# Five weight tiles a step, an earlier token load, and a second product nine slots behind the first

## The chip, the cores and the metric

The kernel runs on all 8 cores of one Trainium2 chip; each core takes 2 of 16 sequences and works alone; all cores get the same weights. The metric is the device time of the slowest core, the median over several executions. The profile is of one execution, taken on its slowest core (core 4).

## The reference

For 16 sequences of 2048 tokens with 1024 features:

```python
q, k, v = X @ Wq.T + bq, X @ Wk.T + bk, X @ Wv.T + bv
s = q @ k.T / 32                    # per sequence; entries with key j > query i are -inf
x = layernorm(X + softmax(s, axis=-2) @ v)      # softmax over the QUERY axis
# feed-forward, bit-linear: activations to 8 bit by their row maximum, weights to -1, 0, 1
h = quant8(x) @ ternary(w1).T                   # 1024 -> 4096
h = silu(depthwise_conv3(h, over tokens) + conv_b)
out = layernorm(x + quant8(h) @ ternary(w2).T)  # 4096 -> 1024
```

`quant8` scales each token by 127 over its largest magnitude and rounds; `ternary` scales the whole matrix by its mean magnitude, rounds and clips. So the weights can be ternarised only when the whole matrix has been read once.

## The kernel before

Each core runs five programs written out by hand (TensorE, VectorE, ScalarE, GpSimd, and SyncE, "SP", which issues most DMAs). They are ordered among themselves by semaphores only; each engine, and each DMA-issuing queue, works strictly in its own order.

**Attention, steps I = 0 to 31** (`NR` = 32 rows of 128 tokens, `NT` = 16 a sequence). Wq and Wk are first multiplied together (`GM`), so that scores are X GM X'. In step I TensorE does two query products (`u_product(2I+8)` and the next, 8 matmuls of 128x512 each, banks B6 and B7 in turn, evicted by ScalarE into `UT`), then the value product of row I (`v_product`, L455), the weighted sum of row I-1 (`values`, L516), and the scores of row I+1 (`scores`, L491). In the last four steps there is no query product. In step 30 `first_token` (L527) adds 256 matmuls of one column. VectorE in step I takes the maximum over the scores of row I (`row_bias`), ternarises two weight tiles (L873), adds the value bias and scales the values, takes the row maximum of row I-2 and quantises it, ternarises two more tiles, and adds the residual of row I-1 with its statistics (`residual_stats`, L826, L832). ScalarE evicts the query products, does the exponentials, normalises row I-2 (L1170), and rounds four weight tiles (L1196, from step 16 on; in steps 0 to 15 absolute sums are taken). GpSimd computes the reciprocal deviation and stores the normalised row to DRAM (`s_xln`) and its quantised form (`s_xq`).

**Weights.** 128 tile loads of 128x1024 (512 KB), four a step by SP: 64 for the mean magnitudes (steps 0 to 15), then 64 to be ternarised into `W1q` and `W2q` (steps 16 to 31). They pass through four staging buffers, `STA` or for the last 16 `STB`; the load of tile w waits until tile w-4 is done with. Behind the four tiles of a step SP loads the input row of the step (`load_x(I)`, L332), which waits until row I-2 has been stored.

**The seam.** After step 31 SP issues `load_tokens(0)`: a transposing DMA of 512 quantised tokens into `F_xq[0]` (L385) and the token scales into `F_m1`. It waits for the last value product, since `F_xq` lies over `WvT`. `F_hs`, `F_y` and others lie over `UT`. `load_tokens(1)` follows it.

**Feed-forward, slots n = 0 to 255 and on** (8 chunks of 512 tokens, 32 blocks of 128 hidden features each). In slot n = 32c + s TensorE does `w1_group(n)` (L628, 8 matmuls) and, from slot 32 + `LAG` on, one `w2_step` (L696, 8 matmuls) of a chunk before. `LAG` is 11. VectorE in slot n: `dequant(n)` (L949), running maximum and minimum of block n-2 (L984, L986; chunk 0 uses transposes instead, L639, L965), `right_tap(n-1)` (L958), `quantise` (L1042) for the second product two slots ahead, and in some slots a residual half (L1056) or statistics (L1065, L1073) of the output rows, at places counted from `LAG`. ScalarE: centre tap (L1231), left scale (L1239), SiLU of block n-1 (L1251), the cast back to bf16 (L1260). GpSimd adds the left tap (L1405) and carries edges between chunks (L1391, L1397). `w1_group(n)` waits for `dequant(n-3)`, `w2_step` for its cast.

**The scale chain.** When the 32 blocks of chunk c are through, the token scale is found. In slots 32(c+1) + r: r = 1 VectorE merges maximum and minimum into `F_A` (L994); r = 3 TensorE transposes (`max_transposes`, L650); r = 4 VectorE reduces (`token_max`, L1006); r = 5 `token_scales` (F_clip L1012, F_rec L1017, F_diag L1021, F_osc L1028); r = 7 TensorE spreads them (`spread_scales`, L658); r = 8 ScalarE copies them out (`copy_scales`, L1267); r = 9 the first `quantise` of chunk c; r = 11 its `w2_step`. Chunk 0 has slots of its own: maximum and scales both in slot 35, spread and copy in slot 38.

## Time and profile before

| what | value |
|---|---|
| time, median of 3 executions | 1499.6 us (1498.48 to 1503.32) |
| the profiled execution | 1502.62 us, its longest span 1501.1 us (core 4) |
| spans of cores 0 to 7 | 1485.2, 1498.8, 1481.7, 1493.0, 1501.1, 1490.9, 1490.7, 1488.3 us |
| busy: TensorE, VectorE, ScalarE, GpSimd | 95%, 77%, 64%, 42% |
| chain that ended last, by engine | PE 74%, DMA 7%, DVE 7%, issue 5%, ACT 3%, POOL 3% |
| bytes moved | 170.30 MB, mean 113 GB/s |

PE is TensorE, DVE VectorE, ACT ScalarE, POOL GpSimd, SPq SyncE's queue. A row of the timeline gives the start, the duration, the engine, the line and operation, output and inputs, the count of merged instructions, and in square brackets the idle time ahead with what ended it. Matmuls overlap: a group of eight lasts 1.89 us in such a row and the next one starts 1.73 us after it. The idle time of an engine that isn't on the path that sets the end costs nothing.

### The profile page before, as it was taken

How to read it: one execution, taken by the hardware profiler on the slowest of the kernel's cores; microseconds unless marked ns; L12 is line 12 of the kernel's file. 1: busy time of each engine (PE TensorE's matmuls, PEld its weight loads, DVE VectorE, ACT ScalarE, POOL GpSimd, SP SyncE). 2: the span in 40 equal slices, each digit the busy share in tenths (PEclk: the TensorE clock that was granted, in tenths of full speed). 3: DMA queues.
4: the chain of work that ended last, by engine and by line, in shares of the span. 5: the costliest groups of instructions: out<-in, count | busy, mean ns of one | idle time of the engine just before them, and what ended most of it. 6: DMA issues, size and time to landing. Idle time of an engine off the chain costs nothing.

```text
span 1501.1 us, 29069 instructions; the slowest of 8 cores (1481.7 to 1501.1 us)
## 1 busy us (share of the span) xinstructions
PE 1423.5 (95%) x7248; PEld 664.1 (44%) x7350; DVE 1158.0 (77%) x2057; ACT 955.5 (64%) x1428; POOL 637.2 (42%) x1068
## 2 busy tenths in 40 slices
PE   6899999999999969979999999999999999999996
PEld 2444444444444534434444444444444444444444
DVE  1047767738877857889899898899899998898853
ACT  0225444427765547977777777777777777777642
POOL 7001122201112225676656665566556665555311
PEclk9899999999999989999999999999999999999998
DMA  9976788846777782011030030030030030010111
GB/s 126 170 197 203 242 274 261 262 142 213 265 268 233 265 225 62 4 34 51 29 86 35 29 92 29 30 92 30 29 92 29 30 92 29 36 51 29 57 71 43
DMA packets 83670, 170.30 MB, mean 113 GB/s; under 512 B 39040, under 2 KB 41376, under 8 KB 83504
## 3 DMA queue, kind: packets, MB, share of 16 engines
q1 hardware_dynamic: 67056, 128.57, 27.1%
q0 software_dynamic: 16448, 39.87, 11.2%
q8 instruction: 61, 1.00, 0.3%
q14 instruction: 105, 0.86, 0.2%
HBM read 132.72 MB, written 41.96 MB: 116 GB/s over the span
## 4 chain that ended last, share of the span: by engine, by line
PE 74%; DMA 7%; DVE 7%; issue 5%; ACT 3%; POOL 3%; SPq 0%; DVEq 0%; POOLq 0%; ACTq 0%
PE scores L696 25%; PE bank L628 22%; PE scores L491 6%; PE bank L516 6%; PE bank L467 6%; PE bank L455 6%; DMA STA<-w2t 3%; POOL F_y L1405 2%; DVE F_y L958 2%; DMA STA<-w1t 1%; DMA WqB<-wq 1%; ACT F_z L1239 1%; ACT F_g L1251 1%; DMA F_xq<-s_xq 1%; DVE F_u L1042 1%
## 5 line engine op out<-in xcount | busy, mean ns | idle before, releaser
L628 PE MATMUL bank<-F_xq,W1q 128*128 128x512 bf16 (+1 forms) x1982 | 479.9, 381 | 15.0 <-DMA F_xq<-s_xq 10.3
L696 PE MATMUL scores<-W2q,F_g 128*128 128x512 fp8e4 x1984 | 463.8, 379 | 7.4 <-ACT F_g L1260 7.4
L1405 POOL TENSOR_TENSOR F_y<-F_y,F_z 128x512 f32<-128x512 f32 (+1 forms) x256 | 344.1, 1344 | 255.7 <-ACT F_z L1239 254.1
L628 PEld LDWEIGHTS bank<-F_xq,W1q 128*128 128x128 fp8e4 x2048 | 199.3, 98 | 250.8 <-issue 23.2
L696 PEld LDWEIGHTS scores<-W2q,F_g 128*128 128x128 bf16 x1984 | 193.5, 98 | 243.2 <-issue 11.6
L1231 ACT ACTIVATE F_y<-F_hs,cols 128x512 f32<-128x512 f32 x256 | 184.3, 720 | 153.3 <-DVE F_hs L949 133.3
L949 DVE TENSOR_TENSOR F_hs<-bank,F_m 128x512 f32<-128x512 f32 (+1 forms) x256 | 175.1, 684 | 66.3 <-PE bank L628 50.9
L1251 ACT ACTIVATE F_g<-F_y,cols 128x512 bf16<-128x512 f32 x256 | 184.0, 719 | 28.2 <-DVE F_y L958 26.3
L958 DVE SCALAR_TENSOR_TENSOR F_y<-F_hs,cols,F_y 128x512 f32<-128x512 f32 (+1 forms) x256 | 191.6, 749 | 9.4 <-POOL F_y L1405 8.9
L1042 DVE TENSOR_TENSOR F_u<-F_g,F_sbc 128x512 int8<-128x512 bf16 x256 | 190.7, 749 | 2.1 <-ACT F_sbc L1267 2.1
L1260 ACT CAST F_g<-F_u 128x512 bf16<-128x512 int8 x256 | 154.5, 605 | 46.6 <-DVE F_u L1042 46.2
L1239 ACT ACTIVATE F_z<-F_hs,cols 128x512 f32<-128x512 f32 x256 | 180.9, 707 | 0.0
L491 PE MATMUL scores<-XT,UT 128*128 128x512 bf16 (+3 forms) x640 | 128.5, 354 | 0.7 <-issue 0.5
L455 PE MATMUL bank<-WvT,XT 128*128 128x512 bf16 x481 | 111.2, 383 | 9.6 <-ACT UT L1152 8.3
L467 PE MATMUL bank<-XT,GM 128*128 128x512 bf16 x512 | 118.4, 386 | 1.7 <-DVE keyb L790 1.5
L1152 ACT ACTIVATE UT<-bank,cvec 128x512 bf16<-128x512 f32 x64 | 43.3, 686 | 118.0 <-PE bank L467 118.0
L984 DVE TENSOR_TENSOR F_Mx<-F_Mx,F_g 128x512 bf16<-128x512 bf16 x210 | 106.7, 508 | 5.7 <-ACT F_g L1251 5.6
L1345 POOL TENSOR_SCALAR ve<-mv 128x1 f32<-128x1 f32 x32 | 8.1, 252 | 228.7 <-DVE mv L837 228.7
L1397 POOL COPY carries<-F_hs 128x2 f32<-128x2 f32 x224 | 71.2, 318 | 70.0 <-DVE F_hs L949 66.6
L986 DVE TENSOR_TENSOR F_Mn<-F_Mn,F_g 128x512 bf16<-128x512 bf16 x210 | 89.5, 426 | 0.0
L491 PEld LDWEIGHTS scores<-XT,UT 128*128 128x128 bf16 x640 | 60.1, 99 | 62.1 <-issue 5.8
L455 PEld LDWEIGHTS bank<-WvT,XT 128*128 128x128 bf16 x512 | 50.0, 99 | 69.4 <-issue 11.9
(137 smaller groups left out, 1446.1 us busy)
## 6 DMA issues: line engine op xcount, KB each, us to landing
STA<-w1t SPq DMA_DIRECT2D x64, 512.0 KB, 6.3
STA<-w2t SPq DMA_DIRECT2D x48, 512.0 KB, 7.3
XS<-x SPq DMA_DIRECT2D x32, 512.0 KB, 4.6
s_xln<-XS POOLq DMA_DIRECT2D x32, 512.0 KB, 5.4
F_xt<-s_xln SPq DMA_DIRECT2D x32, 512.0 KB, 3.4
out<-F_xt SPq DMA_DIRECT2D x31, 512.0 KB, 2.6
XT<-xt POOLq DMA_DIRECT2D x32, 256.0 KB, 16.6
s_xq<-XQ POOLq DMA_DIRECT2D x32, 256.0 KB, 5.4
```

Of the source, the lines that this page charges most:

```text
L455: mm = pe.matmul(out=B[6 + h][:], lhsT=XT[:, t, e8, :], rhs=WvT[:, e8, h * 512:(h + 1) * 512], start=(e8 == 0), stop=(e8 == ECH - 1))
L467: mm = pe.matmul(out=B[6 + i % 2][:], lhsT=GM[:, e8, f * 128:(f + 1) * 128], rhs=XT[:, 4 * g:4 * g + 4, e8, :], start=(e8 == 0), stop=(e8 ...
L491: mm = pe.matmul(out=B[ci][:, 0:n * 128], lhsT=UT[g // 4 % 2][:, f, t % 4 * 128: (t % 4 + 1) * 128], rhs=XT[:, a:a + n, f, :], start=(f == ...
L628: mm = pe.matmul(out=B[4 + (n + 2) % 3][:, 0:w], lhsT=W1q[:, e8, s * 128:(s + 1) * 128], rhs=F_xq[c % 2][:, e8, 512 - w:512], start=(e8 == ...
L696: mm = pe.matmul(out=B[2 * (j % 2) + h][:], lhsT=F_g[:, grow(c, cs), t * 128:(t + 1) * 128], rhs=W2q[:, cs, h * 512:(h + 1) * 512], start= ...
L949: dve.tensor_tensor(out=F_hs[n % 3][:, 2:2 + w], in0=B[4 + (n + 2) % 3][:, 0:w], in1=F_m1[c % 2][:, 0:w], op=ALU.mult).then_inc(hs_done, 1)
L958: dve.scalar_tensor_tensor(out=y, in0=F_hs[n % 3][:, 2:2 + z], scalar=w2c[:, s:s + 1], in1=y, op0=ALU.mult, op1=ALU.add).then_inc(tap2_don ...
L1042: dve.tensor_tensor(out=F_u8[q % 3][:], in0=F_g[:, r:r + 4, t0:t0 + 128], in1=F_sbc[c % 2][:, t0:t0 + 128].unsqueeze(1) .to_broadcast([128 ...
L1231: act.activation(out=F_y[n % 3][:], in_=F_hs[n % 3][:, 1:513], func=AF.Identity, scale=w1c[:, s:s + 1]).then_inc(tap1_done, 1)
L1239: act.activation(out=F_z[n % 2][:], in_=F_hs[n % 3][:, 0:512], func=AF.Identity, scale=w0c[:, s:s + 1]).then_inc(z_done, 1)
L1251: act.activation(out=F_g[:, grow(c, s), :], in_=F_y[n % 3][:], func=AF.Silu, bias=cbc[:, s:s + 1], scale=1.0).then_inc(g_done, 1)
L1405: pool.tensor_tensor(out=y, in0=y, in1=F_z[n % 2][:, a:512], op=ALU.add).then_inc(tap0_done, 1)
```

## The change

- **Tiles.** Steps 17 to 24 take five weight tiles, steps 16 and 25 to 29 four, steps 30 and 31 none. Staging has four more buffers, `STC`, over the first half of `W2q`'s place, given up one by one as tiles 96 and on are written there; a tile goes to the buffer whose last use is longest past. VectorE ternarises all but the last two of a step's tiles at the step's end, the last two in the next step.
- **Query products.** Step 24 has four (56 to 59), step 25 four (60 to 63), and steps 26 and 27 none. Within a step a further product waits for the eviction of the one two before.
- **Tokens.** `F_xq` and the group with `F_hs` change places, so `F_xq[0]` lies over `UT[0]`. `load_tokens(0)` stands in step 30 ahead of that step's row load and waits for the scores of row 27; `load_tokens(1)` waits for those of row 31. GpSimd's first edge copy waits for the last value product.
- **Scale chain.** Transposes at r = 2, maximum and scales at r = 3, spread at r = 5, copy at r = 6, for chunk 0 too (its transposes excepted): its spread moves from slot 38 to 37, its maximum, scales and copy stay.
- **`LAG` is 9**: quantise at r = 7, second product at r = 9; residual halves and statistics of output rows move forward by two slots with it.

```diff
+    STC = [mem.at(R1B + 4096 * i, f"STC{i}", [128, E], F32) for i in range(4)]
...
-    foff = RU
+    foff = RWV
...
-    foff = RWV
+    foff = RU
     F_xq = [F_(f"F_xq{i}", [128, ECH, 512], BF16) for i in range(2)]
...
+    def staging_for(w):
+
+        first_free = 8 if w < 64 else min(8, 4 + max(0, (w - 94) // 4 + 1))
+        return list(range(4)) + list(range(first_free, 8))
+
+    staging, earlier, uses = {}, {}, {}
+    last_use = {k: None for k in range(8)}
+    for w in range(128):
+        k = min(staging_for(w), key=lambda i: -1 if last_use[i] is None else last_use[i])
+        staging[w], earlier[w] = k, last_use[k]
+        uses[w] = 1 + (uses[last_use[k]] if last_use[k] is not None else 0)
+        last_use[k] = w
+    staged = [uses[last_use[4 + k]] for k in range(NXT)]
...
     def weight_tile(w):
 
-        return (STB if w >= 112 else STA)[w % 4]
+        k = staging[w]
+        return STB[k] if w >= 112 else STA[k] if k < 4 else STC[k - 4]
+
+    def weight_tiles(I):
+
+        if I < NT:
+            return list(range(4 * I, 4 * I + 4))
+        a = 64 + 4 * (I - NT) + min(max(I - NT - 1, 0), 8)
+        b = 64 + 4 * (I - NT + 1) + min(max(I - NT, 0), 8)
+        return list(range(min(a, 128), min(b, 128)))
+
+    def query_products(I):
+
+        i = 2 * I + 8
+        if I < NR - 8:
+            return [i, i + 1]
+        return {NR - 8: list(range(i, i + 4)), NR - 7: list(range(i + 2, i + 6))}.get(I, [])
...
-    LAG = 11
+    LAG = 9
...
         def load_weights(w):
-            if w < 4:
+            p = earlier[w]
+            if p is None:
                 sp.wait_ge(g_mm, 16)
                 sp.wait_ge(cw_mm, 1)
-            elif w - 4 >= 64:
-                sp.wait_ge(wtern_done, w - 4 - 63)
-            elif w % 2:
-                sp.wait_ge(absum_act, (w - 4) // 2 + 1)
+            elif p >= 64:
+                sp.wait_ge(wtern_done, p - 63)
+            elif p % 2:
+                sp.wait_ge(absum_act, p // 2 + 1)
             else:
-                sp.wait_ge(absum_dve, (w - 4) // 2 + 1)
+                sp.wait_ge(absum_dve, p // 2 + 1)
             if w == 112:
                 sp.wait_ge(u_mm, 64)
             sp.dma_start(out=weight_tile(w)[:], in_=weight_src(w)
-                         ).then_inc(wst_in[w % 4], 16)
+                         ).then_inc(wst_in[staging[w]], 16)
...
+        def load_tokens(c):
+            par = c % 2
+            w = 512 if c < NC - 1 else 511
+            t0 = 512 * c + 1
+            r0 = t0 + w - 512
+            if c < 2:
+                sp.wait_ge(s_mm, (NR - 4, NR)[c])
+            else:
+                sp.wait_ge(w1_mm, HCH * (c - 1))
+                sp.wait_ge(hs_done, HCH * (c - 1))
+            for p in range(2):
+                sp.wait_ge(xq_stored[p], 16 * min(2 * c + 3 - p, NT))
+            sp.wait_ge(m1_stored, 16 if c < 3 else 32)
+            sp.dma_start_transpose(out=F_xq[par][:], in_=s_xq[r0:r0 + 512, :]
+                                   ).then_inc(xq_in[par], 16)
+            sp.dma_start(out=F_m1[par][:, 0:w],
+                         in_=s_m1[t0:t0 + w].partition_broadcast(128)
+                         ).then_inc(m1_in[par], 16)
+
         for I in range(NR):
-            for k in range(4):
-                load_weights(4 * I + k)
+            for w in weight_tiles(I):
+                load_weights(w)
+            if I == NR - 2:
+                load_tokens(0)
...
-        load_tokens(0)
         load_tokens(1)
...
             for h in range(2):
-                pe.wait_ge(u_done, min(2 * g + 9 + h, 64))
+                pe.wait_ge(u_done, (max(query_products(g)) if query_products(g) else 63) + h)
...
-            if I < NR - 4:
+            if query_products(I):
                 if I >= 1:
                     pe.wait_ge(v_done, 2 * I)
-                u_product(2 * I + 8)
+                u_product(query_products(I)[0])
...
-                u_product(2 * I + 9)
+                for i in query_products(I)[1:]:
+                    pe.wait_ge(u_done, i - 1)
+                    u_product(i)
...
-            c = scales_at(n, 3)
+            c = scales_at(n, 2)
             if c:
                 max_transposes(c)
-            c = scales_at(n, 7)
-            if c:
+            c = scales_at(n, 5)
+            if c is not None:
                 spread_scales(c)
-            if n == HCH + 6:
-                spread_scales(0)
...
             elif I > NT:
-                ternarise(4 * I - 2)
-                ternarise(4 * I - 1)
+                for w in weight_tiles(I - 1)[-2:]:
+                    ternarise(w)
...
             if NT <= I < NR:
-                ternarise(4 * I)
-                ternarise(4 * I + 1)
+                for w in weight_tiles(I)[:-2]:
+                    ternarise(w)
...
-            if n == HCH + 3:
-                token_max(0)
-                token_scales(0)
-            c = scales_at(n, 4)
-            if c:
+            c = scales_at(n, 3)
+            if c is not None:
                 token_max(c)
-            c = scales_at(n, 5)
-            if c:
                 token_scales(c)
...
             if I < NR - 4:
-                u_evac(2 * I + 8)
-                u_evac(2 * I + 9)
+                for i in query_products(I):
+                    u_evac(i)
...
             elif I < NR:
-                round_weights(4 * I)
-                round_weights(4 * I + 1)
+                for w in weight_tiles(I)[:2]:
+                    round_weights(w)
...
             elif I < NR:
-                round_weights(4 * I + 2)
-                round_weights(4 * I + 3)
+                for w in weight_tiles(I)[2:]:
+                    round_weights(w)
...
-            c = scales_at(n, 8)
-            if c:
+            c = scales_at(n, 6)
+            if c is not None:
                 copy_scales(c)
-            if n == HCH + 6:
-                copy_scales(0)
...
-        pool.wait_ge(s_mm, NR)
+        pool.wait_ge(v_mm, 2 * NR)
```

## Rows read from the trace of the kernel before

**Rows 1.** Cores: span, mean granted clock.

```profile
core 4: 1501.1 us, clock 0.980
...
core 6: 1490.7 us, clock 0.985
```

**Rows 2.** Busy time by stretch: length, PE, PEld, DVE, ACT, POOL; PEclk, DMA, GB/s.

```profile
367.20:381.00 13.80, 13.75 (x71) 6.54 (x71) 11.45 (x20) 10.04 (x12) 2.97 (x7) 1.00 0.77 267
...
512.90:526.00 13.10, 11.51 (x282) 9.36 (x283) 9.36 (x18) 7.21 (x9) 2.10 (x4) 0.78 0.88 287
...
552.60:562.80 10.20, 0.00 (x0) 0.00 (x0) 3.78 (x9) 2.53 (x3) 1.88 (x7) 0.76 1.13 221
...
800.00:900.00 100.00, 99.53 (x457) 45.42 (x464) 91.44 (x164) 77.01 (x123) 61.76 (x99) 1.00 0.19 56
```

**Rows 3.** Timeline of core 4, 539 to 580: start, us, engine, line, operation.

```profile
545.51 7.07 PE L516 MATMUL bank<-XT,A_P 128*128 128x512 bf16 x31 [0.69 <-DVE XS L826]
...
547.03 7.36 SPq L385 DMA_TRANSPOSE F_xq<-s_xq  x1
...
562.85 11.37 PE L628 MATMUL bank<-F_xq,W1q 128*128 128x512 bf16 x39 [10.27 <-DMA F_xq<-s_xq]
...
567.44 0.72 ACT L1231 ACTIVATE F_y<-F_hs,cols 128x512 f32<-128x512 f32 x1 [10.51 <-DVE F_hs L949]
```

**Rows 4.** Timeline of core 6, 541 to 564.

```profile
552.60 8.79 PE L628 MATMUL bank<-F_xq,W1q 128*128 128x512 bf16 x40 [1.45 <-DMA F_xq<-s_xq]
...
557.47 0.72 ACT L1231 ACTIVATE F_y<-F_hs,cols 128x512 f32<-128x512 f32 x1 [1.97 <-POOL F_hs L1391]
```

**Rows 5.** Core 6, line 696: ns min/median/max, first and last start.

```profile
L696 PE MATMUL scores<-W2q,F_g x1984: 376/379/631, 655.3 to 1462.8; 128*128 128x512 fp8e4 x199
```

**Rows 6.** Timeline of core 4, 640 to 710 (slots 38 to 43).

```profile
649.37 1.41 PE L658 MATMUL bank<-F_diag,full 128*128 128x512 f32 x2 [2.29 <-DVE F_diag L1021]
...
658.29 0.74 DVE L958 SCALAR_TENSOR_TENSOR F_y<-F_hs,cols,F_y 128x512 f32<-128x512 f32 x1
...
664.17 0.68 DVE L1042 TENSOR_TENSOR F_u<-F_g,F_sbc 128x512 int8<-128x512 bf16 x1
...
665.73 1.89 PE L696 MATMUL scores<-W2q,F_g 128*128 128x512 fp8e4 x8 [4.05 <-ACT F_g L1260]
```

**Rows 7.** Timeline of core 4, 740 to 775 (first chunk boundary).

```profile
746.37 0.69 DVE L994 SCALAR_TENSOR_TENSOR F_A<-F_Mn,F_Mx 128x512 bf16<-128x512 bf16 x1
...
749.59 1.89 PE L628 MATMUL bank<-F_xq,W1q 128*128 128x512 bf16 x8
...
762.07 1.38 POOL L1405 TENSOR_TENSOR F_y<-F_y,F_z 128x512 f32<-128x512 f32 x1 [0.97 <-ACT F_z L1239]
...
762.24 1.24 DVE L1012 TENSOR_SCALAR F_clip<-F_amax 128x4 f32<-128x4 f32 x1
...
765.35 0.67 DVE L949 TENSOR_TENSOR F_hs<-bank,F_m 128x512 f32<-128x512 f32 x1
...
768.08 0.60 ACT L1260 CAST F_g<-F_u 128x512 bf16<-128x512 int8 x1
...
768.47 0.68 DVE L949 TENSOR_TENSOR F_hs<-bank,F_m 128x512 f32<-128x512 f32 x1
...
769.66 1.89 PE L696 MATMUL scores<-W2q,F_g 128*128 128x512 fp8e4 x8
```

**Rows 8.** Core 4, line 1012: ns min/median/max, first and last start.

```profile
L1012 DVE TENSOR_SCALAR F_clip<-F_amax x8: 165/1238/1247, 647.2 to 1421.2; 128x4 f32<-128x4 f32 x8
```

**Rows 9.** Timeline of core 4, 480 to 575 (steps 28 and 29).

```profile
504.25 1.28 DVE L826 TENSOR_TENSOR XS<-bank,XS 128x512 f32<-128x512 f32 x2
...
507.53 5.78 PE L516 MATMUL bank<-XT,A_P 128*128 128x512 bf16 x26
...
518.11 1.28 DVE L826 TENSOR_TENSOR XS<-bank,XS 128x512 f32<-128x512 f32 x2
```

**Rows 10.** Timeline of ScalarE, core 4, 380 to 392.

```profile
388.20 0.69 ACT L1152 ACTIVATE UT<-bank,cvec 128x512 bf16<-128x512 f32 x1 [0.28 <-PE bank L467]
```

More of the change, by code:

```diff
@@ L148, in build_program @@
     XQ8 = mem.at(RQ + 4096, "XQ8", [128, E], I8)
-    NWS = 128
     STA = [mem.at(R1B + 16384 + 4096 * i, f"STA{i}", [128, E], F32) for i in range(4)]
+    STC = [mem.at(R1B + 4096 * i, f"STC{i}", [128, E], F32) for i in range(4)]
     STB = [mem.at(RG + 4096 * i, f"STB{i}", [128, E], F32) for i in range(4)]
@@ L170, in build_program @@
     F_Mx = F_("F_Mx", [128, 512], BF16)
-    assert foff <= RG
+    assert foff <= RS
     foff = RG
@@ L244, in build_program @@
     m1_stored = signal("m1_stored")
-    wst_in = signals("wst_in", 4); absum_dve = signal("absum_dve")
+    tile_in = signals("tile_in", NXT)
+    wst_in = signals("wst_in", 4) + tile_in; absum_dve = signal("absum_dve")
     absum_act = signal("absum_act"); wsum_done = signal("wsum_done")
@@ L268, in build_program @@
     w2_mm = signal("w2_mm")
-    xt_in = signals("xt_in", NXT); res_done = signal("res_done")
+    res_done = signal("res_done")
     bst_done = signal("bst_done"); mv_done = signal("mv_done")
@@ L370, in sync_program @@
                              ).then_inc(m10_in, 16)
-        def load_tokens(c):
-            par = c % 2
-            w = 512 if c < NC - 1 else 511
-            t0 = 512 * c + 1
-            r0 = t0 + w - 512
-            if c == 0:
-                sp.wait_ge(v_mm, 2 * NR)
-            if c >= 2:
-                sp.wait_ge(w1_mm, HCH * (c - 1))
-                sp.wait_ge(hs_done, HCH * (c - 1))
-            for p in range(2):
-                sp.wait_ge(xq_stored[p], 16 * min(2 * c + 3 - p, NT))
-            sp.wait_ge(m1_stored, 16 if c < 3 else 32)
-            sp.dma_start_transpose(out=F_xq[par][:], in_=s_xq[r0:r0 + 512, :]
-                                   ).then_inc(xq_in[par], 16)
-            sp.dma_start(out=F_m1[par][:, 0:w],
-                         in_=s_m1[t0:t0 + w].partition_broadcast(128)
-                         ).then_inc(m1_in[par], 16)
         def load_residual(j):
@@ L394, in load_residual @@
             sp.dma_start(out=F_xt[j % NXT][:], in_=s_xln[j * 128:(j + 1) * 128, :]
-                         ).then_inc(xt_in[j % NXT], 16)
+                         ).then_inc(tile_in[j % NXT], 16)
         def store_last():
@@ L863, in absum @@
         def absum(w):
-            dve.wait_ge(wst_in[w % 4], 16 * (w // 4 + 1))
+            dve.wait_ge(wst_in[staging[w]], 16 * uses[w])
             dve.tensor_reduce(out=absums[:, w:w + 1], in_=weight_tile(w)[:],
@@ L1054, in residual @@
             dve.wait_ge(osc_done, c + 1)
-            dve.wait_ge(xt_in[j % NXT], 16 * (j // NXT + 1))
+            dve.wait_ge(tile_in[j % NXT], 16 * (j // NXT + 1 + staged[j % NXT]))
             dve.scalar_tensor_tensor(out=xt[:, cols], in0=B[2 * (j % 2) + h][:],
@@ L1081, in last_rows @@
             dve.wait_ge(osc_done, c + 1)
-            dve.wait_ge(xt_in[j % NXT], 16 * (j // NXT + 1))
+            dve.wait_ge(tile_in[j % NXT], 16 * (j // NXT + 1 + staged[j % NXT]))
             for q in range(4):
@@ L1186, in absum @@
         def absum(w):
-            act.wait_ge(wst_in[w % 4], 16 * (w // 4 + 1))
+            act.wait_ge(wst_in[staging[w]], 16 * uses[w])
             act.activation(out=weight_tile(w)[:], in_=weight_tile(w)[:],
@@ L1193, in round_weights @@
             col = 3 if w < 96 else 2
-            act.wait_ge(wst_in[w % 4], 16 * (w // 4 + 1))
+            act.wait_ge(wst_in[staging[w]], 16 * uses[w])
             act.wait_ge(mwb_done, 1)
```

## The prediction

> **What bounds the kernel now.** I read the spans of the cores first, then the busy table by stage, the timeline at the seam between the two halves, the same seam on another core, and last the slots and steps that the edit moves.
>
> The time is that of the slowest core, core 4, with core 6 10.4 us behind it [rows 1]. By stage TensorE is the bound almost everywhere [rows 2]: 13.75 of 13.80 us busy in an attention step of the second sequence, 99.5 of 100 us in the feed-forward part. The exception is 552.6 to 562.8, where it does nothing. There the first matmul of the feed-forward waits 10.27 us for F_xq, whose transposing load SP issued only at 547.03, because it stood behind the last row load and the wait for the last value product [rows 3]. The second exception is the head of the feed-forward (slots 0 to 43), where only the first product runs: it ends when the second product starts at 665.73, after TensorE had waited 4.05 us for the cast [rows 6]. From there to the last rows TensorE is full, so a microsecond won before 665.7 is won for the kernel, and an idle one after it is lost.
>
> **The change, part by part.** Terms are for core 4's profiled execution, 1502.6 us, which is 3.0 us above the median shown; I carry the difference over to the median of 1499.6.
>
> *Tokens loaded in step 30.* The load now waits for scores of row 27 and sits on SP ahead of the row load of step 30. Its issue holds SP for 7.36 us, its landing took 15.6 us (547.03 to 562.6) [rows 3]. Issued some two steps (20 us or more) sooner it lands well ahead of its use. Behind it on SP stands the row load of step 30, which in any case waits for the store of an earlier row in that step, so the 7.36 us lie beside a wait. What is late next is the chain of the last row: norm, quantise, residual, statistics, GpSimd's scalars, and only then GpSimd's first edge copy. Core 6 shows this case, as its tokens came almost in time: the last attention matmul ended at 551.15 (552.60 less 1.45) and the first centre tap started at 557.47, 6.3 us later [rows 4]. On core 4 the attention ended at 552.58 (545.51 + 7.07) and the centre tap began at 567.44, 14.9 us later [rows 3]. Gain: 14.9 − 6.3 = 8.5 us; it isn't 10.3, because 1.8 us of the wait lie beside that chain.
>
> The 39 first-product matmuls after the wait took 11.37 us on core 4 at a granted clock that had been 0.76 (partly the 1.2 GHz level) in the idle stretch [rows 2, 3]. From the first centre tap to the first second-product matmul core 4 needed 665.73 − 567.44 = 98.3 us, core 6 655.3 − 557.47 = 97.8 [rows 3 to 6]. So the low clock costs 0.5 us, as ScalarE and VectorE set the pace there. Gain 0.5. The Trainium skill's page "TensorE: Matmul & The Clock Gate", Part 1, says that the array's default is the throttled state and only activity releases it; were TensorE the bound behind the wait, a dozen matmuls at half rate would give back some 2.6 us and not 0.5, and the sum would be 2 us better. The comparison of the two cores speaks for 0.5.
>
> *No weight tiles in steps 30 and 31.* This frees VectorE of two pairs of ternarisations and ScalarE of eight roundings. TensorE waited 0.69 us for VectorE ahead of the last values [rows 3], which goes; the statistics of row 30 come perhaps 0.4 us sooner. Gain 1.1, between 0.5 and 1.8.
>
> *Second product 9 slots behind the first, scale chain forward.* The quantise of (chunk 0, k 0) moves from slot 41 to slot 39, behind the right tap of slot 38 at 658.29. Right tap to next operation is 0.66, quantise to second product 665.73 − 664.17 = 1.56, so it starts near 660.5 instead of 665.7: 5.2 us sooner [rows 6]. But TensorE then has two more groups of the first product before it (3.45 us), since everything after is TensorE-bound; 1.75 us remain. The spread matmul, now at slot 37, waits for the same F_diag as before (649.37 after 2.29 us of waiting [rows 6]), so TensorE reaches it one group earlier and waits 2.3 us longer; the group behind it then ends about when VectorE wants it. I charge 0.2 (0 to 0.5). Gain 1.5.
>
> *Five tiles in steps 17 to 24.* A tile costs ScalarE 1.15 us, VectorE 0.69 and 512 KB of load. In a step of 13.8 us VectorE had 11.45 us of work, ScalarE 10.04, the queues 267 GB/s [rows 2]: they stay below the step, at 12.1, 11.2 and about 305. In the tightest step ScalarE reached the first query eviction 0.28 us ahead of TensorE [rows 10]. But it had waited for tiles, and eight staging buffers relax that. Cost 0 to 1 us, taken as 0.2. The doubled query products in steps 24 and 25 pull six products of 1.73 us forward and leave TensorE's sum.
>
> *Steps 26 to 29 become short.* Without the two query products a step is some 13.7 − 3.5 = 10.2 us for TensorE, and these four still carry four tiles each. Before, only the pairs of steps 28, 29 and 30, 31 did so. VectorE's 11.45 us [rows 2] shrink to some 11.2 by step 28, as the row maximum runs over fewer columns (an estimate), so it falls back by 1.0 us a step. In step 29 values(28) needed at 507.53 what VectorE had ready at 504.9 (504.25 + 0.65): 2.6 us of slack. One step later the tile waits had put that same operation at 518.11, ready at 518.8 [rows 9], 1.1 us past the 517.7 at which it would have been due had not the first token's 256 small matmuls (the 13.1 us stretch, TensorE 11.51 busy [rows 2]) stood in between. Now this lateness builds up from step 26 and meets row 27, which has no such cover. Ends: 0, and 3.1 us (the shortfall of steps 26 and 27, twice 1.0, plus the 1.1 already seen). I take 1.2.
>
> *The scale chain at seven chunk boundaries.* TensorE's transposes now come at 749.59 on the first boundary's clock; F_A is done at 747.06, no wait. But token maximum and scales now fall in one VectorE slot together with the residual statistics, which LAG 9 also moves there. Before, with scales and statistics in slot 69, VectorE began slot 70 at 765.35, its cast ended at 768.68 and the product took it at 769.66: 1.0 us of slack, while it was 3.1 us late (slot 70's first product starts two slots, the spread of 0.86 and one product before 769.66, at 760.2, and ends at 762.0; the rest is its own delay and some 0.2 of signal) [rows 7]. So about 4.0 are tolerated. Now slots 65 to 67 get F_A 0.7, two residuals 1.3, maximum 0.6, scales 1.4 to 2.5 and statistics 0.6, with a blocked quantise 1.1; a plain slot is 2.53 (765.35 to 768.47 less 0.60) of 3.45, so three give back 2.75. Lateness 3.0 to 4.1; stall 0 to 0.2 on this sum, and I allow 0.6 for one more blocked operation. Seven boundaries: 0 to 4 us, taken as 1.2.
>
> The spread between 1.4 and 2.5 is F_clip: 1.24 us while GpSimd's add of 1.38 us runs, 0.165 at the least [rows 7, 8]. The Trainium skill, "SBUF — State Buffer", section on the two sides, says that VectorE and GpSimd share a port pair as an exclusive lock, held for a whole instruction; by it the clip, now 0.6 us later behind the maximum, misses the add, and the boundary would cost nothing; but quantise can meet the add instead. The rows decide nothing between the two.
>
> **Sum.** 8.5 + 0.5 + 1.1 + 1.5 − 0.2 − 1.2 − 1.2 = 9.0 us. 1502.6 becomes 1493.6; from the median 1499.6, **1490.6 us**.
>
> **Rivals.**
> *The boundaries stall (12%).* VectorE's packed slot costs 0.7 us of TensorE each time: 7 x 0.7 = 4.9 instead of 1.2, 1494.3. For it: slack of 1.0 only. Against: the work is the same, only closer together.
> *The short steps stall (10%).* 3 to 4 us before row 28: about 1493. For it: 518.11; against: steps 30 and 31 are free now.
> *The early transposes hurt the rows (4%).* They share the queues with the stores of rows 28 and 29, and the last row load comes late by 5 us: 1495.6.
> *The slowest core is another (7%).* Where tokens waited little, as on core 6 (1.45 us), only some 3 us are won. If such a core is the slowest, 1496 to 1497. Core 6's span speaks against it: 10.4 us shorter.
> *Slower (5%).* VectorE doesn't catch up within a boundary: all 3.8 us of moved work (maximum 0.6, scales 2.5, statistics 0.6) show at each of seven. Then −10.2 + 26.6 = 16 us slower, 1516. The gain is gone from 1.5 us a boundary, and it is slower by 0.3% from 2.1. Against it: three slots' reserve of 2.75 us.
>
> **How the numbers follow.** The likeliest case, 62%, is the sum, with its own range 1487 to 1493.5 (all costs nil; boundary and short-step costs near their middle to upper parts). I call 0.3% (4.5 us) the least that a measurement of this kernel can tell. Faster by more: 62% plus 9 of the boundary rival's 12 and 9 of the short steps' 10, 80%. Within: what is left of these (4), the transposes (4) and the other core (7), 15%. Slower: 5%. The range reaches from 1486 (all costs nil, 11.6 us gained, and 2 us of variation between runs) to 1497.5 (the rivals on the same side, with 1 us of that variation).
>
> **What would show it.** F_xq's transpose issued before 530, no wait of TensorE for it; first centre tap 6 us behind the last attention matmul (right: 5.5 to 6.5; wrong: over 8). First second-product matmul 93 us behind the first centre tap on the profile, where 98 were needed. PE idle in steps 26 to 29 under 3 us in all. At each chunk boundary a wait of TensorE for the cast of at most 0.6 us. The prediction is wrong if TensorE is idle in slots 65 to 72 for over 1 us, or if the last row load lands late and the chain of row 31 starts later than now.

## The result, and the profile after

The changed kernel took 1496.6 us (median of 10 runs, 1493.5 at the least), the kernel before 1501.6 beside it; the ratio is 0.9962, 95% interval 0.9949 to 0.9975: 5.7 us faster, where I had forecast 9.0. The time, 1496.6, lies inside the range and 6.0 us above the forecast of 1490.6. The profiled execution of after took 1496.7 us. In both kernels a few executions were disturbed on a whole die and are left out of every comparison.

The spans of the cores, against [rows 1]:

```profile
core 4: 1487.0 us, clock 0.988
core 5: 1495.1 us, clock 0.981
core 6: 1493.1 us, clock 0.983
```

Core 4 fell from 1501.1 to 1487.0, but now core 5 is the slowest, and core 6 is 2.4 us longer than before. So I cut each core's span at four events which both traces have, and took means over the eight cores (before, after, us):

| stretch | before | after | change | my terms |
|---|---|---|---|---|
| start to the last second key bias (code unchanged) | 306.4 | 308.4 | +2.0 | 0 |
| from there to the last attention matmul | 239.9 | 241.6 | +1.7 | +0.3 |
| to the first centre tap (the seam) | 11.4 | 6.0 | −5.4 | −8.5 |
| first centre tap to the start of the last matmul of `w2_step` ("feed-forward") | 905.6 | 903.0 | −2.6 | −0.8 |
| the tail, with the last row's own matmuls | 27.9 | 27.9 | 0 | 0 |

The first stretch differs by 13 and 15 us between the cores of the two executions (299.6 to 312.2 before, 299.7 to 314.8 after); that is most of what makes a core the slowest. The four others change by −6.3 us together, which agrees with the ratio. Core 5 shows how little the slowest core says of the change: it gained 6.8 us at the seam and 2.0 in the feed-forward, lost 2.9 in the attention part, and yet took 4.2 us longer than before, because its first stretch was 10.1 us longer. In the third stretch, on core 4 the seam was 14.8 us, the worst of all; on core 6 it was 6.3. After, it is 6.0 or 6.1 on every core.

TensorE of core 5 around the seam, in answer to [rows 3, 4, 9]:

```profile
500.60 5.34 PE L549 MATMUL bank<-XT,A_P 128*128 128x512 bf16 x24
...
513.48 7.22 PE L549 MATMUL bank<-XT,A_P 128*128 128x512 bf16 x26 [2.72 <-DVE XS L859]
...
524.92 6.68 PE L560 MATMUL scores<-xq,W1q 128*128 128x1 bf16 x256
531.46 8.89 PE L549 MATMUL bank<-XT,A_P 128*128 128x512 bf16 x28
...
544.14 13.54 PE L549 MATMUL bank<-XT,A_P 128*128 128x512 bf16 x62
557.52 1.89 PE L663 MATMUL bank<-F_xq,W1q 128*128 128x512 bf16 x8
```

And SyncE's queue and ScalarE's first centre tap there:

```profile
515.20 2.88 SPq L379 DMA_DIRECT2D STB<-w2t  x4
527.33 0.33 SPq L363 DMA_DIRECT2D XS<-x  x1
527.91 7.52 SPq L403 DMA_TRANSPOSE F_xq<-s_xq  x1
...
539.75 10.22 SPq L363 DMA_DIRECT2D XS<-x  x2
```
```profile
563.74 0.72 ACT L1259 ACTIVATE F_y<-F_hs,cols 128x512 f32<-128x512 f32 x1 [1.96 <-POOL F_hs L1417]
```

The two stretches of values(30) and values(31) run through as 62 matmuls: the 0.69 us wait of before is gone, and so is the wait for F_xq. The centre tap comes 6.1 us behind the last attention matmul (563.74 less 557.68). New is the 2.72 us ahead of the 26 matmuls of values(28), which before waited for nothing (507.53 in [rows 9]); and these 26 then took 7.22 us where they took 5.78, at a granted clock of 0.80 (between its two levels of 1.2 and 2.4 GHz). Over the stretch with the wait and the first token's matmuls it was 0.87 (after the length and the busy times of the engines, the third number from the end):

```profile
504.00:544.00 40.00, 37.28 (x394) 20.38 (x393) 27.84 (x55) 17.88 (x23) 8.16 (x15) 0.87 0.81 249
```

The head of the feed-forward on core 5, in answer to [rows 6]:

```profile
645.16 2.04 PE L693 MATMUL bank<-F_diag,full 128*128 128x512 f32 x2 [4.68 <-DVE F_diag L1054]
647.00 8.34 PE L663 MATMUL bank<-F_xq,W1q 128*128 128x512 bf16 x32
...
655.17 1.35 POOL L1431 TENSOR_TENSOR F_y<-F_y,F_z 128x512 f32<-128x512 f32 x1 [0.39 <-ACT F_z L1267]
655.32 1.75 DVE L1075 TENSOR_TENSOR F_u<-F_g,F_sbc 128x512 int8<-128x512 bf16 x1
...
657.92 1.89 PE L731 MATMUL scores<-W2q,F_g 128*128 128x512 fp8e4 x8 [2.58 <-ACT F_g L1288]
```

From centre tap to second product it is 94.2 us here, 92.6 to 92.7 on six of the cores (98.0 was the mean of before).

The first chunk boundary on core 5, in answer to [rows 7]: the stretch in which the packed VectorE slot lies.

```profile
752.62 1.75 POOL L1431 TENSOR_TENSOR F_y<-F_y,F_z 128x512 f32<-128x512 f32 x1 [0.59 <-ACT F_z L1267]
...
754.02 0.38 DVE L1045 TENSOR_SCALAR F_clip<-F_amax 128x4 f32<-128x4 f32 x1 [0.17 <-DVE F_amax L1039]
754.49 1.89 PE L663 MATMUL bank<-F_xq,W1q 128*128 128x512 bf16 x8
...
755.66 0.69 DVE L1098 BATCH_NORM_STATS2 F_bst<-F_xt 128x6 f32<-128x512 f32 x1
756.22 1.89 PE L731 MATMUL scores<-W2q,F_g 128*128 128x512 fp8e4 x8
```

and the clip over all eight chunks, against [rows 8]:

```profile
L1045 DVE TENSOR_SCALAR F_clip<-F_amax x8: 170/378/848, 643.0 to 1417.2; 128x4 f32<-128x4 f32 x8
```

TensorE waits for nothing in this boundary. In the rest of the feed-forward, from 670 to 1465, it waits 2.8 us in all (five times); core 4 of before waited 4.3 us (six times) from 667 on.

### The profile page after: what moved, and what is told of

Same layout as the page of the kernel before. It is cut to its first block, busy times and chain, and to the rows that moved or that the text cites. A ratio compares the mean times of both kernels' runs of the same rounds, so it can differ in the third digit from the quotient of the medians.

```text
span 1495.1 us, 29206 instructions; the slowest of 8 cores (1480.8 to 1495.1 us)
## 1 busy us (share of the span) xinstructions
PE 1431.3 (96%) x7350; PEld 664.5 (44%) x7350; DVE 1149.4 (77%) x2057; ACT 956.7 (64%) x1428; POOL 635.5 (43%) x1068
## 3 DMA queue, kind: packets, MB, share of 16 engines
q0 software_dynamic: 16448, 39.87, 11.2%
## 4 chain that ended last, share of the span: by engine, by line
PE 71%; DMA 9%; DVE 7%; issue 5%; ACT 3%; POOL 3%; SPq 1%; DVEq 0%; POOLq 0%; ACTq 0%
PE scores L731 27%; PE bank L663 24%; PE scores L524 5%; PE bank L500 5%; DMA STA<-w1t 4%; PE bank L488 4%; PE bank L549 3%; DMA STA<-w2t 2%; POOL F_y L1431 2%; DMA WqB<-wq 1%; DVE misc L878 1%; DVE F_y L991 1%; ACT F_g L1279 1%; ACT F_z L1267 1%; DVE XQ L893 1%
## 5 line engine op out<-in xcount | busy, mean ns | idle before, releaser
L1431 POOL TENSOR_TENSOR F_y<-F_y,F_z 128x512 f32<-128x512 f32 (+1 forms) x256 | 348.3, 1361 | 251.5 <-ACT F_z L1267 250.7
L991 DVE SCALAR_TENSOR_TENSOR F_y<-F_hs,cols,F_y 128x512 f32<-128x512 f32 (+1 forms) x256 | 190.5, 744 | 12.3 <-POOL F_y L1431 11.2
L488 PE MATMUL bank<-WvT,XT 128*128 128x512 bf16 x512 | 117.4, 383 | 5.7 <-ACT UT L1180 5.7
L1423 POOL COPY carries<-F_hs 128x2 f32<-128x2 f32 x224 | 66.8, 298 | 65.1 <-DVE F_hs L982 63.6
```

The costliest lines, as they stand in the source:

```text
L488: mm = pe.matmul(out=B[6 + h][:], lhsT=XT[:, t, e8, :], rhs=WvT[:, e8, h * 512:(h + 1) * 512], start=(e8 == 0), stop=(e8 == ECH - 1))
L991: dve.scalar_tensor_tensor(out=y, in0=F_hs[n % 3][:, 2:2 + z], scalar=w2c[:, s:s + 1], in1=y, op0=ALU.mult, op1=ALU.add).then_inc(tap2_don ...
L1431: pool.tensor_tensor(out=y, in0=y, in1=F_z[n % 2][:, a:512], op=ALU.add).then_inc(tap0_done, 1)
```

## The experiments

All were timed in five rounds beside the kernel before. On the chip of the first four, cores 0 to 3 took 5 to 9 us longer in the attention part than cores 4 to 7 in each of the four kernels, at a lower mean granted clock (0.972 to 0.977 against 0.979 to 0.989), so the stage figures of these four are means over cores 4 to 7; the others are means over eight. "Attention" is the table's second stretch, "seam" the third.

**The parts alone.** What each keeps of the diff:

```
w_tiles:      weight_tiles, staging_for, query_products as after; load_tokens(0), LAG 11, scales as before
t_tokens:     load_tokens(0) in step 30, F_xq in its new place; the rest as before
l_lag:        LAG 9 and the scale chain's slots; the rest as before
tl_no_tiles:  t_tokens and l_lag together
```

> Only the tile plan of the change: five tiles in steps 17 to 24, four in 25 to 29, none in 30 and 31, with the query products moved to steps 24 and 25; tokens loaded after step 31 and the second product 11 slots behind, as before. Theory A (the short steps 26 to 29 make VectorE late, and TensorE waits for the residual of row 27 ahead of the values of row 28): the stretch from the second key biases to the last attention matmul grows from a mean of 239.9 us over the cores to 241.5 or more, with a wait of 1.3 to 3.6 us at that place and a clock loss behind it; the seam stays at a mean of 11 us from the last attention matmul to the first centre tap; the time is 1 to 3 us above before. Rival B (the stretch grew in the changed kernel because the transposing load shares the queues in steps 30 and 31): the stretch stays at 239.9 or falls by the 0.7 us of the removed wait, and the time is that of before.

> Only the tokens: F_xq and F_hs change places and the first tokens are loaded in step 30; four tiles a step to the end and the second product 11 slots behind, as before. Theory A: the attention stretch stays at 239.9 us, the seam falls to a mean of 6.0 to 6.3 us on every core (from 11.4, and 14.8 on the slowest), so the time falls by some 6 to 8 us, to 1493 to 1495. Rival B: the attention stretch grows by 1.5 us or more, with rows loaded late in steps 30 and 31, and the time falls by 4 us at most.

> Only the lag: second product 9 slots behind the first and the scale chain forward; tiles and tokens as before. My prediction's terms: the stretch from the first centre tap to the second product falls by 5.0 us (98.0 to 93.0), the stretch from there to the last second-product matmul grows by 3.45 for two more groups and by up to 4 for waits at the chunk boundaries; the changed kernel's trace shows growth of 2.4 only. Theory A: growth of 2.4 here too, so 2.6 us faster in all, about 1499. Rival: the growth is 3.5 or more when the rest is as before, and nothing is won within 1 us.

> The change without its tile plan: tokens in step 30 and the lag of 9 as in the changed kernel, but four tiles a step in steps 16 to 31 and two query products a step to step 27. Theory A: the attention stretch is back at 239.9 us, seam 6.0 to 6.3, head 93: the kernel is 2 to 4 us faster than the changed one, about 1492 to 1494. Rival B: the tile plan is needed or harmless, and the time is that of the changed kernel, 1496.6, or above.

| kernel | ratio to before (95%) | attention | seam | feed-forward |
|---|---|---|---|---|
| before (its own chip) | 1 | 239.9 | 11.4 | 905.6 |
| w_tiles | 0.9991 (0.9973 to 1.0008) | 240.2 | 6.3 | 905.4 |
| t_tokens | 1.0036 (1.0018 to 1.0054) | 248.3 | 4.4 | 905.6 |
| l_lag | 0.9988 (0.9966 to 1.0011) | 239.5 | 11.8 | 903.6 |
| tl_no_tiles | 1.0014 (0.9991 to 1.0036) | 249.6 | 4.5 | 903.5 |

This is not a sum of parts as I had drawn it up. The early token load alone makes the kernel slower: it wins 7.0 us at the seam and loses 8.4 in the attention part, which neither theory A nor rival B had. The tile plan alone wins 5.1 at the seam without any early load, where I had expected it to stay at 11 us; on the same chip and cores l_lag, with the old tiles, has 11.8. Nor did its attention part grow to 241.5, although the wait ahead of values(28) is there (0.8 to 3.2 us on the four cores). The ratio of w_tiles shows nothing of the gain, as the slowest core of that chip was always one of cores 0 to 3 in the executions compared, with 249 us of attention; there the seam of l_lag was already 5.2 to 7.1 us, and w_tiles with 6.0 to 6.8 had nothing to win. tl_no_tiles came out as its rival B: the token load needs the tile plan. Core 6 of t_tokens, SyncE and then TensorE:

```profile
511.55 4.24 SPq L373 DMA_DIRECT2D STB<-w2t  x4
516.05 13.40 SPq L397 DMA_TRANSPOSE F_xq<-s_xq  x1
...
530.21 0.33 SPq L357 DMA_DIRECT2D XS<-x  x1
530.64 3.05 SPq L373 DMA_DIRECT2D STB<-w2t  x4
```
```profile
543.40 8.78 PE L543 MATMUL bank<-XT,A_P 128*128 128x512 bf16 x31 [6.21 <-DVE XS L855]
```

Behind four tiles the transposing load held the queue for 13.40 us (11.2 to 16.5 on the eight cores), the row load and the tiles of step 31 went out 14 us late, ScalarE's rounding and VectorE's ternarising of them followed, and values(31) waited 6.21 us for the residual behind them.

**The token load behind the rows.** In t_tokens the load is moved, and keeps its weaker wait:

```diff
-            if I == NR - 2:
-                load_tokens(0)
+        load_tokens(0)
         load_tokens(1)
```

> The token part alone (four tiles in every step, second product 11 behind, old scale chain), but the first tokens' load now stands on SyncE behind the tiles and the row load of step 31 instead of in step 30, without the wait for the last value product. In the token part as it was, the attention part took 247 to 256 us where before took 239 to 241, and on one core the load held the queue for 13.4 us ahead of the row load and the tiles of step 31. Theory A (that hold is what was lost: row 31 and its tiles come late, then VectorE, then the last values): the attention part is back at 239 to 241.5 us, the centre tap at 9 to 14 us behind it, total level with the kernel before within 0.2%. Rival B (the tiles of steps 30 and 31 are slowed by the transposing load's traffic, wherever it is issued, or by the new places in memory): attention part stays above 245.

Ratio 1.0013 (0.9999 to 1.0026); attention 239.9, seam 9.5, feed-forward 905.2. Theory A holds: the early place on SyncE's queue was the whole loss of the attention part, and the new memory places cost nothing. It also shows that the wait for the last value product was hardly a brake: without it the seam is on average only 2 us shorter, and still 14.2 and 15.2 us on two of the cores.

**The whole change with a late token load.**

```diff
-            if I == NR - 2:
-                load_tokens(0)
...
+                sp.wait_ge(v_mm, 2 * NR)
...
+        load_tokens(0)
         load_tokens(1)
```

> The changed kernel once more, beside the variants of this call. Theory: 0.996 of the kernel before (0.9949 to 0.9975 measured), TensorE waits 1.3 to 3.6 us for VectorE's residual ahead of values(28) on most cores, attention part 239 to 244 us, first centre tap 6.0 us behind the last attention matmul.

> The whole change but for the early token load (tokens are loaded behind the last row load and the wait for the last value product, as before). The runs so far show that the tile plan alone brought the first centre tap to 6.2 us behind the last attention matmul (11.4 before), and that the early load alone lost 8 us in the attention part. Theory A (the tile plan closed the gap, the early load adds at most 1 us): level with the changed kernel within 0.15%, centre tap 6.0 to 6.5 us behind. Rival B (as I predicted, the early load is worth 8.5 us of the sum): 5 us or more slower than the changed kernel, centre tap 11 us or more behind.

| kernel | ratio to before (95%) | attention | seam | feed-forward |
|---|---|---|---|---|
| a_again | 0.9979 (0.9964 to 0.9993) | 241.3 | 6.0 | 903.1 |
| wl_late_tokens | 0.9971 (0.9955 to 0.9988) | 241.3 | 6.1 | 903.1 |
| q422_later_queries | 0.9957 (0.9942 to 0.9971) | 239.5 | 6.0 | 903.0 |
| ft29_first_token | 0.9942 (0.9924 to 0.9960) | 238.2 | 5.9 | 903.3 |

Theory A holds, my prediction's step falls: without the early load nothing is lost. The first matmuls on F_xq in wl_late_tokens, core 5 (its load was issued at 535.96 and landed 7.8 us later; the first one of before on core 4 took 15.6):

```profile
543.97 4.26 PE L662 MATMUL bank<-F_xq,W1q 128*128 128x512 bf16 x19 [0.54 <-DMA F_xq<-s_xq]
```

Before, the load went out 5.3 to 7.2 us ahead of the end of the last attention matmul and took 8.5 to 15.6 us, 12.5 in the mean; in wl_late_tokens it goes out 7.2 to 7.5 ahead and takes 7.4 to 8.5, 7.9 in the mean. So the tile plan does two things at once: without tiles in steps 30 and 31 the row load ahead of it is through sooner, and the transposing load itself lands sooner.

The traces show what the second thing hangs on. The load's own data packets took 4.2 to 6.0 us on every core of before and of wl_late_tokens. What differs is the next store of a row, which GpSimd issues for row 30 (`s_xln`, then `s_xq`; queue q0 in the profile, SyncE's is q1). On core 6 of before and on all cores of wl_late_tokens the load landed before the first packet of that store, 0.5 us behind its own last packet. On the seven others of before the store's packets began first, and the load landed 2.4 to 6.7 us behind its last packet. The two stores of before, core 4 and core 6 (their loads were issued at 547.03 and 543.90), and what q0 moved on core 4 from 555.2 to 558.7 (packets, MB, share of the 16 DMA engines; the load's last data packet ended at 556.0, and it landed at 562.6):

```profile
552.00 0.63 POOL L1359 DMA_DIRECT2D s_xln<-XS  x1 [2.02 <-ACT XS L1170]
```
```profile
550.57 0.63 POOL L1359 DMA_DIRECT2D s_xln<-XS  x1 [2.02 <-ACT XS L1170]
```
```profile
q0 software_dynamic: 224, 0.79, 72.2%
```

On core 4 the store follows the load's issue by 5.0 us, on core 6 by 6.7, as in wl_late_tokens (6.4 to 6.7). t_behind_rows splits in the same way: 0.5 us on the three cores whose load landed first, 0.9 to 8.0 on the five others. So a load that goes out some 1.5 us sooner escapes the store. That is read from where the packets lie, as no run moved the store alone, and why the delay is 1 us on one core and 8 on another stays open.

**The wait before values(28).** Two edits of the changed kernel, q422_later_queries and ft29_first_token:

```diff
-        return {NR - 8: list(range(i, i + 4)), NR - 7: list(range(i + 2, i + 6))}.get(I, [])
+        n = {NR - 8: (56, 4), NR - 7: (60, 2), NR - 6: (62, 2)}.get(I, (0, 0))
+        return list(range(n[0], n[0] + n[1]))
```
```diff
-            if I == NR - 2:
+            if I == NR - 3:
                 first_token()
```

> The changed kernel, with the last eight query products as 4, 2, 2 in steps 24, 25, 26 instead of 4, 4 in steps 24, 25, so that step 26 keeps its 3.5 us of query products and only steps 27 to 29 are short with four tiles. Theory A (the wait ahead of values(28) is lateness of tile loads and of VectorE that adds up over the short steps): the wait falls from about 2.7 us to under 1.5, attention part 1 to 2 us shorter, total 1 to 1.5 us faster than the changed kernel. Rival B (each short step loses by its own, because a tile lands 6.6 us after its issue and its buffer comes free only in the step before): the wait stays within 0.5 us, total unchanged.

> The changed kernel, with the 256 small matmuls of the first token moved from step 30 to step 29, in front of values(28). Theory A (they are cover: 7 us of TensorE's work that waits for nothing): the wait of 1.3 to 3.6 us for the residual ahead of values(28) goes, and at most 1 us comes back ahead of values(29); attention part 1.5 to 3 us shorter, total 1.5 to 3 us faster than the changed kernel. Rival B (the lateness only moves one step on, as step 30 has lost its cover): the wait stands ahead of values(29) with the same size, total unchanged within 0.5 us.

ft29_first_token comes out as theory A. q422_later_queries does so in the mean only: the wait falls from 2.1 us (a_again) to 1.1 and the attention part by 1.8, but on three cores 2.0 to 2.7 us of waiting are left, as its rival B would have it. TensorE of core 4 in ft29_first_token: the wait is gone, and no other has come in its place up to the feed-forward.

```profile
496.57 5.82 PE L560 MATMUL scores<-xq,W1q 128*128 128x1 bf16 x219
502.92 1.13 PE L560 MATMUL scores<-xq,W1q 128*128 128x1 bf16 x37 [0.53 <-issue]
503.91 8.66 PE L549 MATMUL bank<-XT,A_P 128*128 128x512 bf16 x26
...
516.79 6.21 PE L549 MATMUL bank<-XT,A_P 128*128 128x512 bf16 x28
...
526.78 13.55 PE L549 MATMUL bank<-XT,A_P 128*128 128x512 bf16 x62
```

What VectorE was late with is seen in the changed kernel, core 6: ScalarE's rounding in step 29, VectorE's ternarising and then the residual of row 27 behind it, and TensorE behind both:

```profile
506.99 2.44 ACT L1224 ACTIVATE STB<-STB,mwb 128x1024 int32<-128x1024 f32 x2 [4.17 <-DMA STB<-w2t]
510.62 1.15 ACT L1224 ACTIVATE STB<-STB,mwb 128x1024 int32<-128x1024 f32 x1 [1.19 <-DMA STB<-w2t]
```
```profile
508.25 0.69 DVE L906 TENSOR_SCALAR W2q<-STB 128x1024 fp8e4<-128x1024 int32 x1 [2.31 <-ACT STB L1224]
509.53 0.69 DVE L906 TENSOR_SCALAR W2q<-STB 128x1024 fp8e4<-128x1024 int32 x1 [0.59 <-ACT STB L1224]
510.14 1.28 DVE L859 TENSOR_TENSOR XS<-bank,XS 128x512 f32<-128x512 f32 x2
```
```profile
510.97 8.70 PE L549 MATMUL bank<-XT,A_P 128*128 128x512 bf16 x26 [3.56 <-DVE XS L859]
```

It was not VectorE's sum of work, as I had it (11.2 us in a step of 10.2), for VectorE itself stood idle for 2.9 us (2.31 + 0.59) ahead of the residual. It was the landing of the tiles, for which ScalarE waited 4.17 us: 4.3 to 10.2 us from issue, median 6.6, into four buffers of which each comes free only when its last tile is ternarised.

**Three tiles a short step; both edits together.**

```
p3_three_tiles:  tiles of steps 16 to 31:  4, 8 x 5, 4, 3, 3, 3, 3, 4, 0    (after: 4, 8 x 5, 4, 4, 4, 4, 4, 0, 0)
p3_ft29:         the same, and first_token in step 29
q422_ft29:       4, 2, 2 query products and first_token in step 29, tiles as after
```

> The changed kernel, with the tiles of steps 16 to 31 as 4, then eight times 5, then 4, 3, 3, 3, 3, 4, 0: each short step (26 to 29) carries three tiles instead of four, and step 30, which has the first token's 256 small matmuls, takes the four. Theory A (a short step has too little time for four tiles, of which the last lands 6 us behind its issue): the wait ahead of values(28) goes to under 0.5 us, attention part 2 us shorter, unless the four tiles in step 30, ahead of the token load, bring a wait of up to 2 us ahead of the last values; total 0 to 2 us faster than the changed kernel. Rival B (the wait is for something else than tiles): it stays at 1.3 to 3.6 us.

> Both edits that helped: the last query products as 4, 2, 2 and the first token's matmuls in step 29. Each alone shortened the attention part, by 1.8 and by 3.1 us (mean over the cores). Theory A (both remove the same wait, and after the second nothing of it is left): 238.2 us, level with the first token's move alone within 0.5 us. Rival B (they add): 236.5 us.

> Three tiles in the short steps, four in step 30, and the first token's matmuls in step 29. Theory A (nothing is left ahead of values(28), so three tiles can win nothing more; step 30 has now four tiles and no cover): attention part 238 to 240 us, at best level with the first token's move alone, and TensorE waits for VectorE ahead of values(30) or values(31). Rival B (VectorE's and the tiles' lateness still costs something in steps 26 to 29): 1 us better than the first token's move alone.

| kernel | ratio to before (95%) | attention | seam | feed-forward |
|---|---|---|---|---|
| p3_three_tiles | 0.9970 (0.9957 to 0.9983) | 241.2 | 5.9 | 903.0 |
| q422_ft29 | 0.9949 (0.9931 to 0.9968) | 238.8 | 6.0 | 903.2 |
| p3_ft29 | 1.0021 (1.0002 to 1.0039) | 248.3 | 4.2 | 903.5 |

With three tiles the wait ahead of values(28) is nil on all eight cores, so it was for the tiles. But the attention part is no shorter, and expectation A missed there. Two cores waited 1.3 and 1.4 us ahead of values(31), and every core stood idle in the middle of the first token's matmuls, 1.2 to 4.1 us and 2.8 in the mean (1.0 in the changed kernel), for nothing that a wait in the kernel explains. Core 4, with the DMA view of 520.8 to 522.2:

```profile
515.47 4.33 PE L560 MATMUL scores<-xq,W1q 128*128 128x1 bf16 x164
523.45 2.61 PE L560 MATMUL scores<-xq,W1q 128*128 128x1 bf16 x92 [3.65 <-issue]
```
```profile
q8 instruction: 1, 0.02, 5.9%
```

Where there is a gap, it lies ahead of one and the same matmul on every core: the 165th here and in the changed kernel, the 180th before. The traces of before, of the changed kernel and of all the experiments have 97 gaps in these matmuls, and every one ends 1.1 to 1.7 us behind the end of a 16 KB packet on the queue that the profile calls "instruction" (here the packet ran from 520.86 to 522.18, and the gap ended at 523.45). So this is TensorE waiting for its own program code, as far as the traces can tell; no run changed that loading. In p3_three_tiles that packet started 3.1 to 6.0 us behind the first token's first matmul, in the changed kernel 1.6 to 3.9. That it is later because the four tiles of step 30 are under way is likely but not shown.

q422_ft29 is level with ft29 alone (238.8 and 238.2 us of attention): both take away one and the same wait. p3_ft29 shows the loss of t_tokens again, from the other side: four tiles in front of the token load in step 30, none in step 31, and no first token as cover. Core 4:

```profile
507.09 11.06 SPq L379 DMA_DIRECT2D STB<-w2t  x4
518.41 9.89 SPq L403 DMA_TRANSPOSE F_xq<-s_xq  x1
...
533.23 4.97 SPq L363 DMA_DIRECT2D XS<-x  x2
```
```profile
539.42 1.29 DVE L859 TENSOR_TENSOR XS<-bank,XS 128x512 f32<-128x512 f32 x2 [6.26 <-DMA XS<-x]
...
540.26 10.01 PE L549 MATMUL bank<-XT,A_P 128*128 128x512 bf16 x32 [6.51 <-DVE XS L859]
```

The row load of step 30 went out only at 533.23, VectorE waited 6.26 us for it and TensorE for VectorE. I had expected 238 to 240 us of attention; it was 248.3, 10 more than in ft29_first_token. The version that beats both kernels is ft29_first_token: 1488.4 us median, where the changed kernel had 1494.3 and the kernel before 1497.5 on the same chip.

## Why the prediction was right, and where it was wrong

- **Tokens loaded in step 30, 8.5 us.** This is the step that failed, in mechanism and in size; with 8.5 of the 9.0 us it was almost the whole sum. That the time still fell inside the range was luck: another part of the same change closed the seam. The signs that I named for it all came (transpose issued at 527.91, no wait, tap 6.0 behind), but wl_late_tokens has the same seam with a late load, and t_tokens lost 8.4 us with an early one. The seam was closed by the tile plan, which I had priced at 1.1 us for those two steps. I had laid the wait for F_xq to the place of the load on the queue, behind the last row load and the wait for the last value product; at the same place, but without tiles in steps 30 and 31, it landed in 7.9 us instead of 12.5. "So the 7.36 us lie beside a wait" holds only without those tiles too: with them the hold of the queue is 13.4 us (t_tokens, core 6), and what stands behind it is the row load and the tiles of step 31. The size was core 4's (14.8 − 6.0 = 8.8); the mean over the cores is 5.4. The time is the slowest core's, and which one that is depends mostly on the first 300 us; core 5, the slowest of after, had needed 304.8 us for it before and 314.8 now. The rival nearest in number is "the slowest core is another", 1496 to 1497, which I gave 7%. Its reason did not hold: core 5 was not a core whose tokens had waited little, for its seam shrank from 12.9 us to 6.0.
- **No tiles in steps 30 and 31, 1.1 us.** The 0.69 us wait went, as said. Its larger work is the point above.
- **The low clock, 0.5 us.** Not separable: 98.3 us on core 4, but 97.8 or 97.9 on five cores with seams from 6.3 to 13.4, among them core 6.
- **Five tiles in steps 17 to 24, 0.2.** Nothing showed: the attention part of w_tiles is 240.2 against 239.9, with its waits of 0.8 to 3.2 us at values(28) in it.
- **Short steps, 1.2 us (0 to 3.1).** The place was right ("meets row 27, which has no such cover", the operation ahead of values(28)), the term mis-sized and its cause off: 1.3 to 3.6 us of waiting, 2.0 in the mean, and on three cores a slower clock behind it; moving cover there gave back 3.1 us, which is the upper bound. Late were the tile loads, not VectorE's own work. My sign, under 3 us idle in steps 26 to 29, missed on core 6 (3.56).
- **LAG 9 and the scale chain, 1.5 us.** Right, and a little more: l_lag's feed-forward is 2.0 us shorter (905.6 to 903.6), though the ratio of that run (0.9966 to 1.0011) can't tell so little from nothing. The spread matmul waits 4.68 us (I had 2.29 + 2.3), the second product comes 92.6 to 94.3 us behind the centre tap (93 predicted).
- **Seven boundaries, 1.2 us.** Nothing was lost. The clip took 0.38 us in the median, not 1.24 [rows 8], so the packed slot was 0.9 us shorter than in my sum.
- **Slower, 5%.** Not seen: the boundaries have their reserve.

The Trainium skill, "SBUF — State Buffer", section "SBUF: two separate sides", has VectorE and GpSimd share a port pair which one of them holds for a whole instruction. I had left it open between this rule and the rows. The trace agrees with the rule on two instructions. The clip that starts at 754.02 ends at 754.40, when GpSimd's add (752.62 + 1.75 = 754.37) ends; the quantise at 655.32 took 1.75 us instead of 0.68 and ends 0.55 us behind an add that ran until 656.52. By the rule the boundaries would cost nothing, and they cost nothing; as they also had their reserve, that alone doesn't prove it.

## What to carry to other kernels

When a wait closes, ask which part of the change closed it: run each part alone, above all where one part clears the queue that another one uses. A long DMA issue (here a transposing load of 5 to 16 us) costs what stands behind it on its queue, so it belongs where nothing urgent stands behind it. A load may also land late beside a store that another engine issues, so look at every queue around a late landing. Work that waits for nothing belongs directly in front of the matmul that is late, here worth 3 us for one changed number. On eight cores a term belongs to all of them by its mean, not to the slowest by its worst case.

## What the runs showed of the hardware

- The first transposing load of 512 x 1024 bf16 (1 MB) took 7.2 to 20.4 us from issue to landing. Its issue held SyncE's queue for 5.3 to 6.4 us in wl_late_tokens, with no tile under way, and for 11.2 to 16.5 in t_tokens, directly behind four tiles of 512 KB. It landed 0.5 us behind its last data packet in wl_late_tokens, and 2.4 to 6.7 us behind it on the seven cores of before where a row's store came in ahead of the landing.
- The clip of 128x4 took 0.16 to 1.25 us and the quantise 0.63 to 1.9. The clip's 1.24 us in [rows 7] and the quantise's 1.75 us on core 5 lie beside a 128x512 add of GpSimd.
- TensorE stood idle for up to 4.1 us in the middle of 256 short matmuls, and went on 1.1 to 1.7 us behind a 16 KB packet of the instruction queue.
- What a short wait costs in clock is not told by its length. The 26 matmuls of values(28) took 5.77 us behind 1.78 us of waiting, 7.22 behind 2.72 and 8.70 behind 3.56 on three cores of the changed kernel, but 5.77 behind 3.12 us on one of a_again. The 256 one-column matmuls bring the same loss without a wait for another engine: in ft29_first_token the 26 behind them took 8.66, in the changed kernel the 28 behind them 8.89 and not 6.21. Moving them moved that loss and did not remove it. Their stretch in ft29_first_token, with the granted clock (partly the 1.2 GHz level) in the third last place:

```profile
496.50:513.00 16.50, 15.97 (x290) 10.53 (x288) 11.50 (x22) 8.06 (x9) 2.87 (x5) 0.69 0.79 276
```
